# Routing of a mixture-of-experts stage: router logits in four chunks beside the odd steps' up products, the best two experts chosen from logits, counts from sums over 2, 4 and 8 tiles, four steps earlier

## The chip, the core and the metric

The program runs on one core of a Trainium2 chip. Time is the device time of one execution in microseconds (us). The core has TensorE (PE, matrix products; PEld is its loading of weights), VectorE (DVE), ScalarE (ACT), GpSimd (POOL), and SyncE (SP), which here only issues DMAs. Each runs its own list of instructions in order, and they wait for one another by semaphores.

## What is computed

Cross-attention of 2048 rows of 256 values, then a feed-forward layer with a shared expert and seven routed ones, of which each row uses two. The part that the change touches:

```python
out = _swiglu(flat, shared_gate, shared_up, shared_down)
logits = flat @ router_w.T
probs = jax.nn.softmax(logits, axis=-1)
top_vals, top_idx = jax.lax.top_k(probs, TOP_K)                      # TOP_K = 2 of 7
top_vals = top_vals / (top_vals.sum(-1, keepdims=True) + 1e-09)
combine = jnp.sum(jax.nn.one_hot(top_idx, E_ROUTED) * top_vals[..., None], axis=1)
for e in range(E_ROUTED):
    eo = _swiglu(flat, routed_gate[e], routed_up[e], routed_down[e])  # silu(x Wg) * (x Wu) Wd
    routed = routed + combine[:, e:e + 1] * eo
return x + jnp.tanh(g_ffn[0]) * (out + routed)
```

All is float32 and each float32 operand of a product is split into a high and a low part, so a product becomes three (`split3`, L106 to 110: high x high, low x high, high x low).

## The kernel before

The rows are 16 tiles of 128, or 4 chunks of 512. After the attention (to about 727 us) the expert stage runs a list of **steps**, numbered k from 0 (`STEP`, L1587). A unit is 256 rows with one expert; it has eight steps, one for each 128 of the 1024 hidden columns. Units 0 to 6 (kind A, steps 0 to 55) are the shared expert on rows that lie in order. From unit 7 on (step 56), units of kind B (256 rows) and S (128 rows) are the routed experts on gathered rows, and one last unit L is shared again. Each engine has its own loop over all steps, written out by hand, and hangs further work on certain values of k; that sets the order of everything here.

In step k TensorE makes the gate product (6 products of 256 columns) into PSUM bank k % 2 of `gates`, the up product (6) into bank 2 + k % 2, and the down product of step k - 3 (6). ScalarE takes silu of the gate (L1852), VectorE multiplies it with up (`hid`, L1920), ScalarE makes the high part of hid (L1826), VectorE the low part (L1880). TensorE may make gate k when silu k - 2 is done, and up k when hid k - 2 is done.

Around this the early steps carry, for chunks 1 to 3 of the rows: the residual of the attention, its moments and a normalisation on VectorE, transposes of the normalised rows on TensorE (`turn`, L1531, 8 transposes for a chunk), and their high and low parts on ScalarE and VectorE (L1537, L1542).

**The routing.** TensorE makes the logits (`logits`, L1545; for each tile and half of the columns one product of 16 columns and one of 8, L1551 and L1552) in steps 15 and 16, behind the down products. VectorE subtracts the largest logit (step 17), ScalarE takes the exponential (step 18, which needs another table than silu), VectorE normalises (19) and finds the first (20) and second (21) best, by value and then by the lowest number (`best`, L2003). TensorE counts in step 23 how many rows of lower number chose each expert (`count_tokens`, L1796): one product with a triangle of ones for the rows of the tile, and one for every tile, which adds its 128 rows to all later tiles (L1805). VectorE makes of these the units of each expert (steps 24, 25), the places of the rows (26, 27), their shares (28) and the expert of each unit (29).

**The gathering.** GpSimd scatters the normalised rows to their places in DRAM (`scatter`, L2182): 16 indirect DMAs for the lower place of each row, with its share in the row, then 16 for the higher place, once VectorE has copied the second share into the rows (step 42, L1975, which waits till the first 16 have landed). SyncE then loads the rows of unit 7 (L1671; it waits for all 32) between pieces 3 and 4 of that unit's weights, in one queue. TensorE transposes them (`x_transposes`, L1702) in step 53, ahead of gate 54.

## Time and profile before

| | us |
|---|---|
| median of 3 runs (lowest, highest) | 1260.37 (1256.46, 1262.2) |
| the profiled execution | 1258.77 |
| its span in the profile | 1257.0 |
| TensorE busy | 1210.9 |
| VectorE busy | 882.4 |
| ScalarE busy | 684.1 |
| GpSimd busy | 250.9 |

The profile is of one execution. Matrix products overlap in it: each row of TensorE starts before the one ahead of it ends, so what a product costs is the distance between starts. The mean granted clock of the execution was 0.979 of full speed.

### The profile page before, as it was taken

The numbers are of one execution on the slowest core, as the hardware profiler recorded it, in microseconds if no ns is written. First come the engines' busy times: TensorE is split into PE (matmuls) and PEld (weight loads), VectorE is DVE, ScalarE is ACT, GpSimd is POOL, SyncE is SP. The second block draws the span as 40 slices with busy tenths as digits, with TensorE's granted clock in tenths as the row PEclk, the third lists the DMA queues.
The fourth block names the chain that finished last, engine by engine and source line by source line (L and its number), as shares of the span: only waits on it lengthen the run. The fifth ranks groups of instructions, "written<-read, shape, count | busy, mean of one in ns | idle before, by whom it ended". The sixth has DMA issues, their size and how long they took to land.

```text
span 1257.0 us, 19975 instructions
## 1 busy us (share of the span) xinstructions
PE 1210.9 (96%) x7275; PEld 1064.8 (85%) x7275; DVE 882.4 (70%) x1643; ACT 684.1 (54%) x1105; POOL 250.9 (20%) x244
## 2 busy tenths in 40 slices
PE   5999999999999999999999999998999999999996
PEld 3788778887877887788778799998999999999996
DVE  6587754767876566687567783645878888887884
ACT  5676633337665343666453232334767777776772
POOL 3531024400000441000036300064112112112121
PEclk8999989999999999999999997998999999999999
DMA  4200058000001000000121000044677777877764
GB/s 137 93 1 1 1 106 155 1 1 1 1 1 35 1 1 1 1 1 1 68 71 64 1 1 1 1 152 168 200 216 226 234 229 227 238 224 236 239 175 143
DMA packets 61998, 114.75 MB, mean 91 GB/s; under 512 B 5709, under 2 KB 39886, under 8 KB 61902
## 3 DMA queue, kind: packets, MB, share of 16 engines
q1 hardware_dynamic: 53758, 104.26, 27.1%
q0 software_dynamic: 7008, 9.21, 4.0%
q8 instruction: 58, 0.95, 0.3%
q14 instruction: 38, 0.31, 0.1%
q10 hardware_dynamic: 1136, 0.02, 0.0%
HBM read 95.02 MB, written 18.45 MB: 90 GB/s over the span
## 4 chain that ended last, share of the span: by engine, by line
PE 80%; DVE 7%; ACT 5%; issue 3%; DMA 2%; POOL 2%; DVEq 1%; SPq 0%; POOLq 0%; ACTq 0%
PE quad L108 25%; PE quad L109 24%; PE quad L110 24%; POOL expert_in L2182 1%; DVE ring_lo L1115 1%; PE quad L851 1%; ACT E L977 1%; PE quad L867 1%; ACT E L983 1%; DVE racc L1125 1%; ACT ring_hi L972 1%; PE quad L1702 1%; DMA x_rows<-in_x 1%; DMA routed<-y_rows,target 1%; DMA routed_here<-routed 1%
## 5 line engine op out<-in xcount | busy, mean ns | idle before, releaser
L1852 ACT ACTIVATE act_g<-quad 128x256 f32<-128x256 f32 x216 | 83.0, 385 | 177.0 <-PE quad L110 174.9
L1920 DVE TENSOR_TENSOR hid<-act_g,quad 128x256 f32<-128x256 f32 x216 | 90.6, 420 | 88.8 <-PE quad L110 84.7
L108 PE MATMUL quad<-h_hi,a_hi 128*128 128x256 f32 x480 | 139.9, 291 | 5.8 <-DVE a_lo L1368 5.4
L109 PE MATMUL quad<-h_hi,a_lo 128*128 128x256 f32 x480 | 138.0, 288 | 0.0
L110 PE MATMUL quad<-h_lo,a_hi 128*128 128x256 f32 x480 | 137.8, 287 | 0.0
L108 PE MATMUL quad<-ring_hi,v_hi 128*128 128x512 f32 (+1 forms) x312 | 126.6, 406 | 4.4 <-DVE ring_lo L1115 3.3
L2175 POOL DMA_INDIRECT routed<-y_rows,target x38 | 64.8, 1704 | 310.3 <-ACT y_rows L1835 305.4
L1115 DVE TENSOR_TENSOR ring_lo<-E,ring_hi 128x512 fp32r<-128x512 f32 (+1 forms) x156 | 108.2, 733 | 26.0 <-ACT ring_hi L972 25.7
L108 PE MATMUL quad<-h_hi,k_hi 128*128 128x512 f32 (+1 forms) x312 | 124.4, 399 | 0.7 <-DVE mx L1095 0.7
L977 ACT ACTIVATE E<-E,neg_max,key_rstd 128x2048 f32<-128x2048 f32 (+1 forms) x39 | 81.9, 2100 | 78.5 <-DVE neg_max L1104 78.5
L109 PE MATMUL quad<-ring_hi,v_lo 128*128 128x512 f32 (+1 forms) x312 | 123.5, 396 | 0.0
L110 PE MATMUL quad<-ring_lo,v_hi 128*128 128x512 f32 (+1 forms) x312 | 123.1, 394 | 0.0
L109 PE MATMUL quad<-h_hi,k_lo 128*128 128x512 f32 (+1 forms) x312 | 123.0, 394 | 0.0
L110 PE MATMUL quad<-h_lo,k_hi 128*128 128x512 f32 (+1 forms) x312 | 121.9, 391 | 0.0
L1315 POOL TENSOR_TENSOR u_lo<-u_f,u_hi 128x512 fp32r<-128x512 f32 x24 | 39.0, 1646 | 397.5 <-ACT u_hi L988 397.5
L1095 DVE CUSTOM_DVE_ANT_0 E<-quad,rstd_all 128x1024 f32<-128x1024 f32 (+1 forms) x78 | 94.5, 1223 | 26.2 <-PE quad L110 15.7
L972 ACT ACTIVATE ring_hi<-E 128x512 fp32r<-128x512 f32 (+1 forms) x156 | 92.3, 625 | 32.5 <-PE quad L110 31.1
L1368 DVE TENSOR_TENSOR b_lo<-w_raw,b_hi 128x1024 fp32r<-128x1024 f32 x72 | 88.0, 1223 | 19.6 <-ACT b_hi L1365 19.5
L108 PEld LDWEIGHTS quad<-h_hi,a_hi 128*128 128x128 f32 x480 | 94.3, 196 | 6.8 <-issue 5.9
L109 PEld LDWEIGHTS quad<-h_hi,a_lo 128*128 128x128 f32 x480 | 94.2, 196 | 0.0
L110 PEld LDWEIGHTS quad<-h_lo,a_hi 128*128 128x128 f32 x480 | 94.0, 196 | 0.0
L1368 DVE TENSOR_TENSOR a_lo<-w_raw,a_hi 128x1024 fp32r<-128x1024 f32 x66 | 80.7, 1223 | 10.1 <-ACT a_hi L1365 9.6
(287 smaller groups left out, 3346.6 us busy)
## 6 DMA issues: line engine op xcount, KB each, us to landing
w_raw<-in_w SPq DMA_DIRECT2D x138, 512.0 KB, 4.7
expert_in<-zeros SPq DMA_DIRECT2D x2, 2451.0 KB, 25.6
ex_rows<-expert_in SPq DMA_DIRECT2D x16, 258.0 KB, 4.7
racc<-rinv SPq DMA_DIRECT2D x12, 256.0 KB, 3.8
a_raw<-in_w SPq DMA_DIRECT2D x6, 512.0 KB, 4.7
x_rows<-in_x SPq DMA_DIRECT2D x4, 512.0 KB, 9.2
routed<-zeros SPq DMA_DIRECT2D x2, 1024.0 KB, 18.2
routed_here<-routed SPq DMA_DIRECT2D x4, 512.0 KB, 5.5
```

The source lines that it names most:

```text
L108: nc.tensor.matmul(dst, w_hi, m_hi, start=start, stop=False)
L109: nc.tensor.matmul(dst, w_lo, m_hi, start=False, stop=False)
L110: return nc.tensor.matmul(dst, w_hi, m_lo, start=False, stop=stop)
L972: nc.scalar.activation(ring_hi[0:r, n % RING, :], piece(t, c, r), ACT.Copy).then_inc(hi_done, 1)
L977: nc.scalar.activation(tile_of(t, r), tile_of(t, r), ACT.Exp, bias=neg_max[0:r, p:p + 1], scale=g.key_rstd[0:r, t:t + 1], accum_out=zsum[0 ...
L1095: nc.vector.tensor_tensor_reduce(out=E[0:r, :, slot, :], in0=quad[0:r, 2 * h:2 * h + 2, :], in1=rstd_all[0:r, 2 * h * CW:(2 * h + 2) * CW] ...
L1115: nc.vector.tensor_tensor(ring_lo[0:r, n % RING, :], piece(t, c, r), ring_hi[0:r, n % RING, :].bitcast(F32), ALU.subtract).then_inc(lo_don ...
L1315: ins = nc.gpsimd.tensor_tensor(u_lo[c][:, e, :], u_f[c % 2][:, e, :], u_hi[c][:, e, :].bitcast(F32), ALU.subtract)
L1368: nc.vector.tensor_tensor(g.w_lo[w][m][:, cols], raw, g.w_hi[w][m][:, cols].bitcast(F32), ALU.subtract).then_inc(g.w_split[k], 1)
L1852: nc.scalar.activation(act_g[:, k % HIDDEN], gates[:, k % 2, :], ACT.Silu).then_inc(act_done, 1)
L1920: nc.vector.tensor_tensor(hid[:, k % HIDDEN], act_g[:, k % HIDDEN], gates[:, 2 + k % 2, :], ALU.mult).then_inc(hid_done, 1)
L2175: nc.gpsimd.indirect_dma_start(g.sums[:, :], bass.IndirectOffsetOnAxis(ap=target[:, u % 4, i:i + 1], axis=0), y_rows[:, i, :], None, compu ...
```

## The change

The logits of a chunk are made in steps 3, 11, 13 and 15, between the gate and the up product, into the free upper half of the bank that the up product of odd steps uses. The turns, moments and normalisations are each a step earlier, and so are the transposes of chunk 3 of the attention's result. VectorE reads the logits in step 15, ahead of hid, and chooses the best two from the logits less their largest (steps 16, 17); the numbers of the experts are stored less 8, so that the mask and the number come out of one operation. In step 18 it adds `taken` over 2, 4 and 8 tiles, and TensorE counts in step 19 with those sums: one product each adds the left tile, pair, four and eight to its right neighbour, and two give the total. What follows is four steps earlier than before; the softmax's sum and reciprocal now stand in step 24, ahead of the shares, and the second shares are copied in step 38. The exponential is in step 19.

```diff
--- before.py
+++ after.py
@@ -1443,7 +1443,7 @@
     assert g.v_at + 2 * g.v_size - 11 * 1024 >= g.rstd_at + 6 * DH * DFF * 4
     g.set_b_at = (g.e_at + E_HALF - CW * 4, g.e_at, g.ring_at)
     stats = g.tiny("stats", [P, NT, 6])
-    logits_of = high[:, 3, 0:NT * 16].rearrange("p (t e) -> p t e", e=16)
+    logits_of = low[:, 3, UW:UW + NT * 16].rearrange("p (t e) -> p t e", e=16)
     hand = g.hand = Store()
     ld_x = g.semaphores(*(f"ld_x{c}" for c in range(NC)))
     (hand.rows_pe, hand.x1_done, hand.norm_done, hand.cols_pe, hand.hi_done, hand.lo_done, hand.logit_pe
@@ -1544,7 +1544,8 @@
 
     def logits(pe, c):
 
-        pe.wait_ge(hand.lo_done, NC)
+
+        pe.wait_ge(hand.lo_done, c + 1)
         for t in range(c * TPC, (c + 1) * TPC):
             ts = slice(t * P, (t + 1) * P)
             for e in range(DH):
...
@@ -1617,11 +1619,13 @@
...
+    by_number = numbers[:, 0:ROUTED].unsqueeze(1).broadcast_to([P, NT, ROUTED])
     top, spot, is_first, weight, part = (tiny(n, [P, 2, NT]) for n in ("top", "spot", "is_first", "weight", "part"))
+    of2, of4, of8 = (flat(pos[:])[:, i * ROUTED:(i + NT // n) * ROUTED].rearrange("p (t e) -> p t e", e=ROUTED)
+                     for i, n in ((0, 2), (NT // 2, 4), (NT * 3 // 4, 8)))
...
@@ -1636,6 +1640,7 @@
 
     ranks = outs[:, 3, 0:(NT + 1) * ROUTED].rearrange("p (t e) -> p t e", e=ROUTED)
     total = ranks[:, NT, :]
+    LOGITS = (3, 11, 13, 15)
     CONSTS = 8 + 2 * SLOT_UNITS + 3
     routed = g.place("routed_here", [P, NT, D], F32, g.e_at + 6 * CW * 4)
     routed_here = g.semaphores(*(f"routed_here{c}" for c in range(NC)))
@@ -1776,19 +1781,18 @@
                 pe.wait_ge(hid_done, k - 1)
             if f == 0:
                 weights_ready(min(u, END), 1)
+            if k in LOGITS:
+                hand.logits(pe, LOGITS.index(k))
             up_or_gate(k, 2 + k % 2, 1).then_inc(up_pe, 1)
             if k and small(k - 1):
                 turn_hid(k - 1)
             if k >= LAG:
                 down(k - LAG)
-            if k == 2:
+            if k == 1:
                 hand.rows(pe, 3)
-            if k in (9, 11, 13):
-                hand.turn(pe, (k - 7) // 2)
-            if k in (15, 16):
-                hand.logits(pe, 2 * k - 30)
-                hand.logits(pe, 2 * k - 29)
-            if k == 23:
+            if k in (8, 10, 12):
+                hand.turn(pe, (k - 6) // 2)
+            if k == 19:
                 count_tokens()
             if f == (1 if small(k) else 5) and HEAD <= u + 1 < END:
                 x_transposes(u + 1)
@@ -1798,13 +1802,16 @@
             pe.wait_ge(consts, CONSTS)
             pe.wait_ge(taken_done, 1)
             nc.tensor.matmul(ranks[:, 0:NT, :], tri[:], taken[:, :, 0:ROUTED], start=True, stop=False)
-
-            nc.tensor.matmul(total, g.ones[:], taken[:, 0, 0:ROUTED], start=False, stop=False)
-            for t in range(NT):
-                to = NT + 1 if t else NT
-                ins = nc.tensor.matmul(ranks[:, t + 1:to, :], g.ones[:],
-                                       taken[:, t:t + 1, 0:ROUTED].broadcast_to([P, to - t - 1, ROUTED]),
-                                       start=False, stop=(t == NT - 1))
+            by2 = ranks[:, 0:NT, :].rearrange("p (a b) e -> p a b e", b=2)
+            nc.tensor.matmul(by2[:, :, 1, :], g.ones[:], taken[:].rearrange("p (a b) e -> p a b e", b=2)[:, :, 0, 0:ROUTED],
+                             start=False, stop=False)
+            for part, n in ((of2, 2), (of4, 4), (of8, 8)):
+                to = ranks[:, 0:NT, :].rearrange("p (a b c) e -> p a b c e", b=2, c=n)[:, :, 1]
+                left = part.rearrange("p (a b) e -> p a b e", b=2)[:, :, 0, :]
+                nc.tensor.matmul(to, g.ones[:], left.unsqueeze(2).broadcast_to([P, NT // n // 2, n, ROUTED]),
+                                 start=False, stop=(n == 8))
+            for i in range(2):
+                ins = nc.tensor.matmul(total, g.ones[:], of8[:, i, :], start=(i == 0), stop=(i == 1))
             ins.then_inc(rank_pe, 1)
 
         pe.sem_inc(x_cols_pe, HEAD)
@@ -1855,13 +1862,13 @@
             if u == HEAD and f == 5:
                 act.wait_ge(y_added, HEAD)
                 act.sem_inc(y_rows_done, HEAD)
-            if k == 18:
+            if k == 19:
                 act.wait_ge(max_done, 1)
                 nc.scalar.activation(flat(probs[:]), flat(probs[:]), ACT.Exp).then_inc(exp_done, 1)
             if k and not small(k - 1):
                 high(k - 1)
-            if k in (10, 12, 14):
-                hand.high_columns(act, (k - 8) // 2)
+            if k in (9, 11, 13):
+                hand.high_columns(act, (k - 7) // 2)
             if f == (2 if small(k) else 6) and HEAD <= u + 1 < END:
                 x_high(u + 1)
             if piece_at(u, f):
@@ -1917,6 +1924,8 @@
                 weight_piece(nc, a, dve, "low", g, *piece_at(*STEP[k - 1]))
             dve.wait_ge(act_done, k + 1)
             dve.wait_ge(up_pe, k + 1)
+            if k == LOGITS[-1]:
+                take_logits()
             nc.vector.tensor_tensor(hid[:, k % HIDDEN], act_g[:, k % HIDDEN], gates[:, 2 + k % 2, :], ALU.mult
                                     ).then_inc(hid_done, 1)
             if f == (2 if small(k) else 6) and HEAD <= u + 1 < END:
@@ -1929,101 +1938,115 @@
 
             if k == 0:
                 hand.moments(dve, 2)
+            if k == 2:
+                hand.residual(dve, 3)
             if k == 3:
-                hand.residual(dve, 3)
+                hand.moments(dve, 3)
             if k == 4:
-                hand.moments(dve, 3)
+                hand.variance(dve, TPC, NT)
             if k == 5:
-                hand.variance(dve, TPC, NT)
-            if k == 6:
                 hand.root_guess(dve, TPC, NT)
                 hand.root_steps(dve, TPC, NT, 1)
+            if k == 6:
+                hand.root_steps(dve, TPC, NT, 2)
             if k == 7:
-                hand.root_steps(dve, TPC, NT, 2)
+                hand.normalise(dve, 1)
             if k == 8:
-                hand.normalise(dve, 1)
-            if k == 9:
                 hand.normalise(dve, 2)
-            if k == 11:
+            if k == 10:
                 hand.normalise(dve, 3)
-            if k in (10, 12, 14):
-                hand.low_columns(dve, (k - 8) // 2)
+            if k in (9, 11, 13):
+                hand.low_columns(dve, (k - 7) // 2)
+            if k == LOGITS[-1]:
+                below_best()
+            if k == 16:
+                best()
             if k == 17:
-                softmax_max()
-            if k == 19:
-                softmax_norm()
+                second()
+            if k == 18:
+                taken_sums()
             if k == 20:
-                best(0)
-            if k == 21:
-                best(1)
-            if k == 24:
                 units_each()
                 units_spared()
-            if k == 25:
+            if k == 21:
                 units_small()
                 units_up_to()
-            if k == 26:
+            if k == 22:
                 first_places()
-            if k == 27:
+            if k == 23:
                 places()
-            if k == 28:
+            if k == 24:
+                softmax()
                 shares()
-            if k == 29:
+            if k == 25:
                 unit_experts()
-            if k == 42:
+            if k == 38:
                 dve.wait_ge(scattered, 16 * NT)
                 nc.vector.tensor_copy(g.xn[:, :, D + 1], g.share[:, 1, :]).then_inc(high_shares, 1)
 
 
-        def softmax_max():
+        def take_logits():
             dve.wait_ge(hand.logit_pe, NC)
-            nc.vector.memset(probs[:, :, ROUTED:8], -1.0)
             nc.vector.tensor_copy(probs[:, :, 0:ROUTED], hand.logits_of[:, :, 0:ROUTED])
             dve.drain()
             nc.vector.tensor_tensor(probs[:, :, 0:ROUTED], hand.logits_of[:, :, 8:8 + ROUTED], probs[:, :, 0:ROUTED],
                                     ALU.add)
+
+        def below_best():
+
             dve.drain()
             nc.vector.reduce_max(row[:], probs[:, :, 0:ROUTED], AX.X)
             dve.drain()
-            nc.vector.tensor_tensor(probs[:, :, 0:ROUTED], probs[:, :, 0:ROUTED], wide(row[:]), ALU.subtract
+            nc.vector.tensor_tensor(probs[:, :, 0:ROUTED], probs[:, :, 0:ROUTED], wide(row[:]), ALU.subtract)
+
+        def number_of_first(k, value, level):
+
+
+            nc.vector.scalar_tensor_tensor(pos[:, :, 0:ROUTED], value, level, by_number, ALU.is_ge, ALU.mult)
+            dve.drain()
+            nc.vector.tensor_reduce(row[:], pos[:, :, 0:ROUTED], AX.X, ALU.min)
+            dve.drain()
+            nc.vector.tensor_tensor(chosen[k], by_number, wide(row[:]), ALU.is_equal)
+            dve.drain()
+
+        def best():
+
+            dve.wait_ge(consts, CONSTS)
+            dve.drain()
+            number_of_first(0, probs[:, :, 0:ROUTED], 0.0)
+            nc.vector.scalar_tensor_tensor(past[:, :, 0:ROUTED], chosen[0], -3e38, probs[:, :, 0:ROUTED],
+                                           ALU.mult, ALU.add)
+
+        def second():
+
+            dve.drain()
+            nc.vector.tensor_reduce(probs[:, :, ROUTED], past[:, :, 0:ROUTED], AX.X, ALU.max)
+            dve.drain()
+            nc.vector.tensor_tensor(past[:, :, 0:ROUTED], past[:, :, 0:ROUTED], wide(probs[:, :, ROUTED]), ALU.subtract
                                     ).then_inc(max_done, 1)
-
-        def softmax_norm():
-
-            valid = probs[:, :, 0:ROUTED]
+            dve.drain()
+            number_of_first(1, past[:, :, 0:ROUTED], 0.0)
+            nc.vector.tensor_tensor(taken[:, :, 0:ROUTED], chosen[0], chosen[1], ALU.add)
+
+        def taken_sums():
+
+            few = taken[:, :, 0:ROUTED]
+            for to in (of2, of4, of8):
+                dve.drain()
+                two = few.rearrange("p (a b) e -> p a b e", b=2)
+                ins = nc.vector.tensor_tensor(to, two[:, :, 0, :], two[:, :, 1, :], ALU.add)
+                few = to
+            ins.then_inc(taken_done, 1)
+
+        def softmax():
+
             dve.wait_ge(exp_done, 1)
-            nc.vector.reduce_sum(row[:], valid, AX.X)
-            dve.drain()
-            nc.vector.reciprocal(g.ny[:], row[:])
...
-
-        def best(k):
-
...
-            if k == 0:
-                dve.wait_ge(consts, CONSTS)
-            nc.vector.reduce_max(top[:, k, :], valid, AX.X)
-            dve.drain()
-            nc.vector.tensor_tensor(pos[:, :, 0:ROUTED], valid, wide(top[:, k, :]), ALU.is_equal)
-            nc.vector.scalar_tensor_tensor(pos[:, :, 0:ROUTED], number, 8.0, pos[:, :, 0:ROUTED], ALU.subtract, ALU.mult)
...
+            nc.vector.reduce_sum(row[:], probs[:, :, 0:ROUTED], AX.X)
+            dve.drain()
+            nc.vector.reciprocal(top[:, 0, :], row[:])
+            dve.drain()
+            nc.vector.tensor_tensor(top[:, 1, :], probs[:, :, ROUTED], top[:, 0, :], ALU.mult)
+            dve.drain()
...
@@ -2184,7 +2207,7 @@
         for e in range(8):
-            nc.gpsimd.memset(numbers[:, e:e + 1], float(e)).then_inc(consts, 1)
+            nc.gpsimd.memset(numbers[:, e:e + 1], float(e - 8)).then_inc(consts, 1)
```

**TensorE, the logits.** Before, at the end of step 15: the last down products (`a_hi`, `a_lo` with numbers 113 and 116 are the shared expert's down weights, 111 and 114 gate, 112 and 115 up), then the first of 32 products of the logits in a row (`rw` is the router's matrix).

```order
L108 MATMUL quad<-a_hi_113,hid_hi 128x256
L109 MATMUL quad<-a_hi_113,hid_lo 128x256
L110 MATMUL quad<-a_lo_116,hid_hi 128x256
L1551 MATMUL quad<-rw,h_hi 128x16
L1552 MATMUL quad<-rw,h_lo 128x8
L1551 MATMUL quad<-rw,h_hi 128x16
L1552 MATMUL quad<-rw,h_lo 128x8
```

After, the end of step 10 and the start of step 11: down products, the eight transposes of chunk 2, the gate product of step 11, then the first of the 16 products of chunk 1.

```order
L109 MATMUL quad<-a_hi_113,hid_lo 128x256
L110 MATMUL quad<-a_lo_116,hid_hi 128x256
L1531 MATMUL quad<-ident,xn 128x128 x8
L108 MATMUL quad<-h_hi,a_hi_111 128x256
L109 MATMUL quad<-h_hi,a_lo_114 128x256
L110 MATMUL quad<-h_lo,a_hi_111 128x256
L108 MATMUL quad<-h_hi,a_hi_111 128x256
L109 MATMUL quad<-h_hi,a_lo_114 128x256
L110 MATMUL quad<-h_lo,a_hi_111 128x256
L1552 MATMUL quad<-rw,h_hi 128x16
L1553 MATMUL quad<-rw,h_lo 128x8
```

The logits have moved from the end of two steps into the middle of four, half as many at a time, and stand one gate product behind a turn.

**TensorE, the count.** Before, in step 23, behind the down products (`tri` is the triangle, `ones` the matrix of ones, `taken` is 1 for both experts chosen):

```order
L110 MATMUL quad<-a_lo_116,hid_hi 128x256
L1800 MATMUL quad<-taken,tri 128x112
L1802 MATMUL quad<-taken,ones 128x7
L1805 MATMUL quad<-taken,ones 128x105 x2
L1805 MATMUL quad<-taken,ones 128x98
...
L1805 MATMUL quad<-taken,ones 128x14
L1805 MATMUL quad<-taken,ones 128x7
L108 MATMUL quad<-h_hi,a_hi_111 128x256
```

After, in step 19 (`pos` holds the sums over tiles):

```order
L110 MATMUL quad<-a_lo_116,hid_hi 128x256
L1804 MATMUL quad<-taken,tri 128x112
L1806 MATMUL quad<-taken,ones 128x8x7
L1811 MATMUL quad<-pos,ones 128x4x14
L1811 MATMUL quad<-pos,ones 128x2x28
L1811 MATMUL quad<-pos,ones 128x56
L1814 MATMUL quad<-pos,ones 128x7 x2
L108 MATMUL quad<-h_hi,a_hi_111 128x256
```

Seventeen products that follow the one with the triangle have become six.

**VectorE, the choice.** Before, from hid of step 20 on:

```order
L1920 TENSOR_TENSOR hid<-act_g,quad 128x256
L1880 TENSOR_TENSOR hid_lo<-hid,hid_hi 128x256
L2010 TENSOR_REDUCE top<-probs 128x16
L2012 TENSOR_TENSOR pos<-probs,top 128x16x7
L2014 SCALAR_TENSOR_TENSOR pos<-numbers,pos 128x16x7
L2016 TENSOR_REDUCE c_ssq<-pos 128x16
L2018 TENSOR_SCALAR c_ssq<-c_ssq 128x16
L2020 TENSOR_TENSOR chosen<-numbers,c_ssq 128x16x7
L2023 SCALAR_TENSOR_TENSOR probs<-chosen,probs 128x16x7
L1920 TENSOR_TENSOR hid<-act_g,quad 128x256
L1880 TENSOR_TENSOR hid_lo<-hid,hid_hi 128x256
```

After, from the low part of step 14 to step 16:

```order
L1887 TENSOR_TENSOR hid_lo<-hid,hid_hi 128x256
L1990 COPY probs<-quad 128x16x7
L1992 TENSOR_TENSOR probs<-quad,probs 128x16x7
L1929 TENSOR_TENSOR hid<-act_g,quad 128x256
L1887 TENSOR_TENSOR hid_lo<-hid,hid_hi 128x256
L1998 TENSOR_REDUCE c_ssq<-probs 128x16
L2000 TENSOR_TENSOR probs<-probs,c_ssq 128x16x7
L1929 TENSOR_TENSOR hid<-act_g,quad 128x256
L1887 TENSOR_TENSOR hid_lo<-hid,hid_hi 128x256
L2005 SCALAR_TENSOR_TENSOR pos<-probs,numbers 128x16x7
L2007 TENSOR_REDUCE c_ssq<-pos 128x16
L2009 TENSOR_TENSOR chosen<-numbers,c_ssq 128x16x7
```

The reading of the logits now stands ahead of hid of step 15, and the work of the choice is one or two operations shorter for each expert and lies four to five steps earlier.

## Rows read from the trace of the kernel before

**Rows 1.** The page: busy time of the engines.

```profile
PE 1210.9 (96%) x7275; PEld 1064.8 (85%) x7275; DVE 882.4 (70%) x1643; ACT 684.1 (54%) x1105; POOL 250.9 (20%) x244
```

**Rows 2.** Waits of TensorE: who waited for whom, us in total, times, longest.

```profile
PE quad L108 <- DVE b_lo L1368: 5.4, 3, 1.8
...
PE quad L1702 <- DMA ex_rows<-expert_in: 4.2, 1, 4.2
...
PE quad L1800 <- DVE taken L2026: 0.6, 1, 0.6
...
PE quad L108 <- DVE hid L1920: 0.4, 1, 0.4
```

**Rows 3.** Stretch: us, TensorE busy (records), granted clock, DMA share, GB/s.

```profile
766.74:783.74 17.00, 17.00 (x81) 0.50 0.00 1
```

**Rows 4.** TensorE in order of time: start, duration; first logits, ends of two steps.

```profile
763.82 0.26 PE L1551 MATMUL quad<-rw,h_hi 128*128 128x16 f32 x1
763.93 0.25 PE L1552 MATMUL quad<-rw,h_lo 128*128 128x8 f32 x1
...
785.04 0.28 PE L108 MATMUL quad<-h_hi,a_hi 128*128 128x256 f32 x1
...
787.18 0.28 PE L108 MATMUL quad<-h_hi,a_hi 128*128 128x256 f32 x1
```

**Rows 5.** Small products of the attention in the chain, and stretches around such.

```profile
219.25 1.68 PE quad L851 x16
...
620.18 3.62 PE quad L867 x32
...
216.00:286.00 70.00, 70.00 (x330) 1.00 0.00 1
...
623.50:626.50 3.00, 3.00 (x9) 0.50 0.00 0
```

**Rows 6.** TensorE in order of time: the count, idle time in brackets.

```profile
796.50 0.45 PE L1800 MATMUL quad<-taken,tri 128*128 128x112 f32 x2 [0.56 <-DVE taken L2026]
...
796.93 3.72 PE L1805 MATMUL quad<-taken,ones 128*128 128x105 f32 x32
800.51 0.36 PE L108 MATMUL quad<-h_hi,a_hi 128*128 128x256 f32 x1
```

**Rows 7.** VectorE in order of time: step 21 begins.

```profile
793.42 0.42 DVE L1920 TENSOR_TENSOR hid<-act_g,quad 128x256 f32<-128x256 f32 x1
793.76 0.42 DVE L1880 TENSOR_TENSOR hid_lo<-hid,hid_hi 128x256 fp32r<-128x256 f32 x1
794.09 0.26 DVE L2010 TENSOR_REDUCE top<-probs 128x16 f32<-128x112 f32 x1
794.43 0.28 DVE L2012 TENSOR_TENSOR pos<-probs,top 128x112 f32<-128x112 f32 x1
```

**Rows 8.** GpSimd: first scatter of each sixteen; chain: the last scatter, the rows' load.

```profile
817.43 1.25 POOL L2182 DMA_INDIRECT expert_in<-xn,place_of  x1 [100.53 <-DVE xn L2052]
...
842.71 0.95 POOL L2182 DMA_INDIRECT expert_in<-xn,place_of  x1 [4.71 <-DVE xn L1975]
...
864.60 2.53 DMA expert_in<-xn,place_of
...
867.14 2.72 DMA ex_rows<-expert_in
```

**Rows 9.** TensorE in order of time: step 53's transposes, start of unit 7.

```profile
870.00 1.09 PE L1702 MATMUL quad<-ident,ex_rows 128*128 128x128 f32 x4 [4.21 <-DMA ex_rows<-expert_in]
...
877.40 0.34 PE L108 MATMUL quad<-h_hi,b_hi 128*128 128x256 f32 x1
```

**Rows 10.** ScalarE in order of time: silu of step 24, weights of unit 7.

```profile
801.56 0.39 ACT L1852 ACTIVATE act_g<-quad 128x256 f32<-128x256 f32 x1 [4.37 <-PE quad L110]
...
872.00 1.06 ACT L1365 ACTIVATE b_hi<-w_raw 128x1024 fp32r<-128x1024 f32 x1 [8.99 <-DMA w_raw<-in_w]
```

**Rows 11.** Stretch behind one of the six waits for weights: columns as in rows 3.

```profile
971.50:974.50 3.00, 3.00 (x17) 0.50 0.86 204
```

23 lines of the change are left out of this document (5 added, 18 removed).

## The prediction

> **What bounds the kernel.** The page's busy times come first: TensorE works 1210.9 of 1257.0 us [rows 1]. So a change pays only where TensorE waits or runs slowly. The list of what TensorE waited for comes next: in the expert stage it names the DMA of the gathered rows (4.2 us, once), `taken` of VectorE (0.6), `hid` (0.4), and the splitting of weights (5.4 for `b_lo` and as much for `a_lo`, six waits of 1.8 further on) [rows 2]. Last the stretches with the granted clock, for what no wait shows: from 766.74 to 783.74 TensorE is busy all the time, but at 0.50 of full speed, 1.2 of 2.4 GHz [rows 3]. In order of time the router's 64 small products lie in and just ahead of that stretch. A normal step takes 2.145 us (785.04 to 787.18) for 18 products of 256 columns, 0.119 each [rows 4]. I count what TensorE does beyond that.
>
> The profiled execution took 1258.77 us, 1.77 more than its span and 1.60 below the median of three runs, 1260.37. The sum starts from 1258.77.
>
> **Term A, the logits: 7.8 us.** Before, 32 small products end step 15 and 32 end step 16. At full clock they start 0.11 us apart (763.82, 763.93). From 763.82, the third of them, to 785.04, where step 18 ends, stand 62 small and 54 large ones: 21.2 us. At full clock it would be 62 x 0.111 + 54 x 0.119 = 13.3 [rows 3, 4]. So 7.9 us are the clock's alone. After, the same 64 come in four bursts of 16 (1.8 us each) in steps 3, 11, 13 and 15. Does such a burst bring the clock down? The nearest rows: 16 products of one column in 1.7 us, eight times in two stretches of the attention (one shown, the other alike), both at 1.00 throughout; 32 of them, 3.6 us from 620.2 on, left it at 0.50 [rows 5]. I go by the rows that have 16. Two more changes between small and large products cost 0.1. The ends are 7.8 gained and some 4 lost (rival 3 goes further).
>
> **Term B, the count: 2.9 us.** Before: 0.56 waiting, 0.43 for two products, and 32 records of the sums over ever fewer columns in 3.58 us, 0.112 each: 4.57 [rows 6]. After, seven products make 14 records: 14 x 0.112 = 1.6, 1.7 with the change of operands. The wait goes if VectorE is in time. It counts at step 19 what `taken_sums` has ready in step 18. On VectorE hid and its low part take 0.34 and 0.33 from start to start, an operation of the routing with its drain 0.34 [rows 7]. Step 15: take_logits 0.67, the pair 0.67, two more 0.65, together 2.0; step 16: 0.67 + four operations 1.4 = 2.1; step 17: 0.67 + six 2.0 = 2.7; step 18: 0.67 + three short ones 0.8. VectorE enters step 18 0.6 us late and is ready 2.1 us after the up products; TensorE has four groups of six products before the count, 2.9 us. So the wait goes; if it stays B is 2.4.
>
> **Term C, the gathered rows: 6.9 us.** The chain ahead of the first routed unit: shares in step 28; GpSimd scatters from 817.43; it then stands 4.7 us until VectorE has copied the second shares in step 42, and scatters on from 842.71; the last scatter starts at 864.60 and lands 2.5 us later; the rows are fetched in 2.7; TensorE, free at 865.8, starts on them at 870.00 [rows 8, 9]. With the idle time the clock fell: from 870.00 to 877.40 are 7.4 us, for four transposes (0.4 at full clock) and 36 large products (4.3). So 4.2 + 7.4 - 4.7 = 6.9 us are to be had.
>
> Do the rows come in time? Step 24 begins at 801.56 before [rows 10], after at 801.56 - 7.8 - 2.9 = 790.9. The first scatters come 817.43 - (801.56 + 4 x 2.145) = 7.3 us after step 28 begins. After, the same work sits in step 24, with the softmax's three operations more (1.0) and the add of the shared output no longer a step ahead (0.7 less): 790.9 + 7.6 = 798.5. The sixteen take 20.6 us (pattern of one each 1.27), to 819, and are landed by 821.6. The second copy moves from step 42 to 38: 842.71 - 801.56 - 4 x 2.145 = 32.6 us after step 24 begins, plus 0.3 for term D: 823.8, so the first scatters hold it up no more than before. Even with all the old 27.3 us (842.71 to 870.00) the rows are there at 851.1. TensorE is free for them at 865.8 - 7.8 - 2.9 + 0.3 = 855.4. Slack 4.3 us: this much may go wrong in the routing before C shrinks, and then by the microsecond.
>
> SyncE's queue has two pieces of weights behind those rows; ScalarE waited 9.0 us for one, until 872.00, 2.0 after the rows [rows 10]. After, it is there at 853; ScalarE gets to it at about 852.6 and TensorE three steps later. Nothing lost.
>
> **Term D, VectorE late: minus 0.3.** Before, the routing of steps 27 and 28 made hid so late that TensorE waited 0.4 [rows 2]. After, step 24 has the 1.0 of the softmax more and enters 0.7 less late. Bounds: 0.4 gained, 3 lost.
>
> **Costed at nothing.** The transposes of chunk 3 stand in step 1, up to 0.9 us sooner than before; the list of waits has none for h_new in this stage, so the end is 0.7, and I take 0. Turns, moments and normalisations move together; turn 3 in step 12 needs the low columns of step 11, ready at about the same 2.9 us, since the shared add now stands ahead of them: 0 to 0.3. ScalarE's two table changes for the exponential move from step 18 to 19, where the count's 1.7 us on TensorE cover them. The choice has two operations fewer each time, which nobody waits for. Behind 877.4 the program is as before and moves as a whole, its scatter-adds, loads of weights and the last stores with it. The six waits of 1.8 stay; the clock fell behind two of them, for 3 us and a little each (one shown), and kept 1.00 behind four [rows 11]. Which ones do may change from run to run at 1.6 us each, plus or minus 3 on any one number.
>
> **Sum.** 7.8 + 2.9 + 6.9 - 0.3 = 17.3; 1258.8 - 17.3 = 1241.5. As the median lay above the profiled run, I forecast 1242.
>
> **The rivals.**
> 1. *The clock falls at the new bursts too.* Steps 10 and 11, and 12 and 13, make: turn 0.87 us, six large products 0.71, burst 1.8. If transposes hold the clock no better than small products do, 2.7 of these 3.4 us are weak; before, the clock fell 3 us after the first small product. A fall lasts 3 us and, with a burst at half speed behind it, up to 7, so it costs 1.6 to 3.4. Two of them: 1242 + 3 to 7 = 1245 to 1249. Against it: the eight bursts at 1.00 [rows 5]. Chance 0.15.
> The Trainium skill, "TensorE: Matmul & The Clock Gate", Part 4: PE-mode transpose, says that the full clock "doesn't engage for transpose-mode (it doesn't count as PE-busy the same way)". By that rule the time is rival 1's. No run here shows it so far: the turns of before stand alone among large products.
> 2. *The rows come late, or VectorE holds TensorE up.* Step 24 is the fullest of the routing; if it overruns by 6 to 10 us, or TensorE waits for hid or `taken` in several steps, 2 to 6 us of C and B go: 1244 to 1248. For it: three of the four steps 15 to 18 are full or over (2.0, 2.1, 2.7 of 2.145). Against: 4.3 us of slack. Chance 0.08.
> 3. *Slower: the clock stays down from burst to burst.* The burst of step 3 brings it down, those of 11, 13 and 15 hold it, as the second 32 held it before. Then some ten steps run at half (1.7 lost in each), and three turns and four bursts lose 9 more: 26 us; 1241 + 26 = 1267. It makes the kernel slower from 17.3 us lost, 35 us at half clock. Against: [rows 5] again. Chance 0.02.
> 4. *It does not do what it says:* the rows are waited for as before, since something else than the routing's step sets them, and the logits gain only part: 1250. Chance 0.02.
>
> The new bank of the logits is that of the odd steps' up products. VectorE reads it ahead of hid in step 15, while TensorE is two steps from writing it: hid is 0.7 late once, and TensorE wants it only two steps later (4.29 less the up product's 0.71 and its own 0.4).
>
> **How the numbers follow.** Forecast, 1238 to 1245: 0.73; rival 1: 0.15; rival 2: 0.08; rivals 3 and 4: 0.02 each. Eight in ten reach over most of rivals 1 and 2: 1237 to 1248.5. Below 0.5% (6.3 us, to 1254.1) a measurement cannot tell a change from none. Faster 0.94, same 0.04, slower 0.02.
>
> **What would show it.** A: the clock at 1.00 in steps 3 to 17. B: 14 records of count products, no idle time ahead. C: no DMA ahead of the transposes of the gathered rows, full clock behind. D: one wait for hid, under 1 us. The forecast is wrong if 0.50 stands between steps 3 and 17, if a wait for `ex_rows` is left, or if waits for hid or `taken` come to over 2 us.

## The result, and the profile after

| us | before | after |
|---|---|---|
| median, lowest to highest | 1260.7 (1256.46 to 1262.2, 4 runs) | 1249.55 (1247.18 to 1250.79, 4 runs) |
| the profiled execution | 1258.77 | 1249.31 |
| ratio, 95% interval | | 0.9908 (0.989 to 0.9926) |

The changed kernel is 11.2 us faster. The forecast was 1242 and its range ended at 1248.5, so the sign was right and the size was not: 17.3 us were promised. The difference is clearly above 0.5%.

I cut both profiled executions at two places: the first gate product of the expert stage, and the first product of unit 7 (the end of [rows 9]). Between them lies all that the change touches.

| us | to the first gate | gate 0 to unit 7 | unit 7 to the end | sum |
|---|---|---|---|---|
| before | 727.73 | 149.67 | 381.37 | 1258.77 |
| after | 730.19 | 132.71 | 386.41 | 1249.31 |
| difference | +2.5 | -17.0 | +5.0 | -9.5 |

So the changed stretch gained 17.0 us, nearly the 17.3 of the sum. The program behind it has the same instructions and the same waits, and took 5.0 us more. The attention ahead of it took 2.5 us more in this one execution; in a second profile of the same kernel it took 727.83 and has no part in the matter.

The page's busy times, after:

```profile
PE 1203.2 (96%) x7253; PEld 1057.7 (85%) x7253; DVE 882.0 (71%) x1640; ACT 684.2 (55%) x1105; POOL 248.2 (20%) x244
```

The waits of TensorE, after (who waited for whom, us in total, times, longest):

```profile
PE quad L108 <- DVE b_lo L1368: 5.5, 3, 1.8
PE quad L108 <- DVE a_lo L1368: 5.4, 3, 1.8
...
PE quad L108 <- DVE hid L1929: 1.4, 1, 1.4
```

Against [rows 1], TensorE is busy 7.7 us less, though it makes nearly the same products. The shorter count is 2.5 of it (22 records fewer); most of the rest is the clock, which was at half for 46.6 us in this execution and for 55.5 in that of before. Against [rows 2], `ex_rows` and `taken` are gone, the six waits of 1.8 are there as before, and the wait for `hid` has grown from 0.4 to 1.4.

The granted clock by stretches, after. The columns are length, TensorE busy (records), clock, DMA share, GB/s:

```profile
734.00:774.00 40.00, 40.00 (x343) 1.00 0.01 2
774.00:782.00 8.00, 8.00 (x69) 1.00 0.00 0
782.00:862.00 80.00, 78.64 (x661) 1.00 0.37 122
...
957.00:959.50 2.50, 2.50 (x15) 0.55 0.88 208
1004.80:1007.80 3.00, 3.00 (x17) 0.54 1.00 254
1052.80:1055.80 3.00, 3.00 (x17) 0.51 1.01 227
1100.80:1103.80 3.00, 3.00 (x16) 0.50 1.00 256
1148.80:1151.80 3.00, 3.00 (x16) 0.50 1.02 234
```

The first three rows answer [rows 3]: full clock over all four bursts of logits, the count and the gathered rows. The last five answer [rows 11]: the clock is at half, 1.2 GHz, behind the second, third, fourth, fifth and sixth of the six waits. Before, it was so behind the second [rows 11] and the sixth only, as the same view of the kernel before shows:

```profile
974.90:1159.00 184.10, 176.91 (x1501) 1.00 0.78 232
1159.30:1162.30 3.00, 3.00 (x16) 0.50 0.91 218
```

Here are two of the waits of the kernel after in the timeline of TensorE (start, duration, idle time ahead):

```profile
956.25 0.36 PE L108 MATMUL quad<-h_hi,b_hi 128*128 128x256 f32 x1 [1.82 <-DVE b_lo L1368]
...
1004.03 0.36 PE L108 MATMUL quad<-h_hi,a_hi 128*128 128x256 f32 x1 [1.82 <-DVE a_lo L1368]
```

From one wait to the next it takes 46.5 us where the clock stays up (909.73 to 956.25) and 47.8 to 48.1 where it fell (956.25 to 1004.03): a fall costs 1.3 to 1.6 us. Three more falls are some 4.3 us. The end of the program, where the clock falls in both kernels, had 9.1 us at half instead of 7.7, which is 0.7. Together 5.0, the whole loss behind unit 7.

### The profile page after: what moved, and what is told of

Same layout as the page of the kernel before. It is cut to its first block, busy times and chain, and to the rows that moved or that the text cites. A ratio compares the mean times of both kernels' runs of the same rounds, so it can differ in the third digit from the quotient of the medians.

```text
span 1247.2 us, 19932 instructions
## 1 busy us (share of the span) xinstructions
PE 1203.2 (96%) x7253; PEld 1057.7 (85%) x7253; DVE 882.0 (71%) x1640; ACT 684.2 (55%) x1105; POOL 248.2 (20%) x244
## 4 chain that ended last, share of the span: by engine, by line
PE 83%; DVE 6%; ACT 5%; issue 3%; DMA 2%; DVEq 1%; POOLq 0%; POOL 0%; SPq 0%; ACTq 0%
PE quad L108 26%; PE quad L109 26%; PE quad L110 26%; DVE ring_lo L1115 1%; PE quad L851 1%; ACT E L977 1%; PE quad L867 1%; ACT E L983 1%; DVE racc L1125 1%; ACT ring_hi L972 1%; PE quad L1707 1%; DMA routed<-y_rows,target 1%; DMA routed_here<-routed 1%; PE quad L859 1%; PE quad L423 0%
## 5 line engine op out<-in xcount | busy, mean ns | idle before, releaser
L1115 DVE TENSOR_TENSOR ring_lo<-E,ring_hi 128x512 fp32r<-128x512 f32 (+1 forms) x156 | 108.3, 732 | 27.3 <-ACT ring_hi L972 26.9
L1095 DVE CUSTOM_DVE_ANT_0 E<-quad,rstd_all 128x1024 f32<-128x1024 f32 (+1 forms) x78 | 94.5, 1223 | 28.1 <-PE quad L110 15.7
L1368 DVE TENSOR_TENSOR b_lo<-w_raw,b_hi 128x1024 fp32r<-128x1024 f32 x72 | 88.0, 1222 | 10.7 <-ACT b_hi L1365 10.6
L108 PE MATMUL quad<-h_hi,b_hi 128*128 128x256 f32 x288 | 82.5, 287 | 5.5 <-DVE b_lo L1368 5.5
```

The source lines that it names most:

```text
L108: nc.tensor.matmul(dst, w_hi, m_hi, start=start, stop=False)
L1095: nc.vector.tensor_tensor_reduce(out=E[0:r, :, slot, :], in0=quad[0:r, 2 * h:2 * h + 2, :], in1=rstd_all[0:r, 2 * h * CW:(2 * h + 2) * CW] ...
L1115: nc.vector.tensor_tensor(ring_lo[0:r, n % RING, :], piece(t, c, r), ring_hi[0:r, n % RING, :].bitcast(F32), ALU.subtract).then_inc(lo_don ...
L1368: nc.vector.tensor_tensor(g.w_lo[w][m][:, cols], raw, g.w_hi[w][m][:, cols].bitcast(F32), ALU.subtract).then_inc(g.w_split[k], 1)
```

## The experiments

The theory after the result (F): the change gained what it should in its own stage, and the clock took 5 us back at the six waits of 1.8, whose falls do not stay the same when the program ahead moves. The rivals: the five falls of that profile are chance of one execution (N); the missing microseconds are a cost of the change itself that the cut hides, such as a slower start of the stage (S); or the traffic of the scatters, which now comes some 16 us sooner, does something to what follows (G).

**The two kernels again** (no edit).

> The kernel before, unchanged, for a second profile. Theory F (the clock falls behind the six waits of 1.8 us differently in the two kernels): its stage from unit 7 to the end has 1 to 3 falls again, as the first profile had 2, and the mean clock of its runs lies at or below 0.980. Rival N (the falls are drawn anew in every run, the same on average in both kernels): the number of falls differs freely, 0 to 5. Time 1257 to 1262 by both.

> The kernel after, unchanged, for a second profile. Theory F: 4 or 5 falls at the six waits again, stage from unit 7 on 386 us as in the first, head (gate of step 0 to unit 7) 132.7. Rival N: 1 to 5 falls, and over the runs the mean time is 16.6 us below before but for chance. Rival S (another cost, in the stage of attention or at the start, came with the change): the gate of step 0 starts 2 to 3 us later than before in this profile too.

Measured: 1259.17 (1254.44 to 1263.95, 12 runs) and 1245.26 (1243.44 to 1247.0, 5 runs; ratio 0.9882, 0.9859 to 0.9905). Their profiles: 727.18 + 149.77 + 381.58, and 727.83 + 132.70 + 386.31. The head (gate 0 to unit 7) gained 17.1 again and the tail lost 4.7 again. Before had falls at waits 2 and 6 again, after at waits 2 to 6 again. So the five falls are not chance of one execution; that the kernel before has always two is not shown by this: two of the versions below have its routing and four falls (ScalarE's piece first, and the logits alone). The start is within 0.7 us (727.18 and 727.83), and S falls. Of the two medians of the kernel after, 1249.55 and 1245.26, the second lies within the range; over all nine executions the mean is 1247.2, against 1260.1 for 61 executions of the kernel before beside the experiments.

**ScalarE's piece of the next weights first, on each kernel.** In the step ahead of such a wait ScalarE has other work in front of the piece of weights.

```diff
+            early = f == LAG and small(k)
+            if early:
+                weight_piece(nc, a, act, "high", g, *piece_at(u, f))
             if f == LAG and HEAD < u <= END:
                 take_y_rows(u - 1)
...
-            if piece_at(u, f):
+            if piece_at(u, f) and not early:
```

> The kernel before, but in the last step of each small unit ScalarE makes the high part of the weight piece ahead of the shared-out rows (y_rows), not behind them. The six waits of 1.8 us shrink to 0.3 to 1.1 us each, and no fall of the clock stands behind them. Against before: 6 x 0.7 to 1.5 = 4 to 9 us from the waits and 2 falls x 1.7 us: 1250 to 1255. By theory F and rival N alike.

> The kernel after with the same edit as the last. Theory F: it gains the waits and five falls x 1.7 us, so more than the last run gained on before, and against that run it stands where the prediction put the change, 16 to 17 us below: 1234 to 1238. Rival N: the same. Rival S: the difference between this run and the last stays at 11 us, 1239 to 1244.

Measured: 1260.3 (12 runs) and 1248.76 (6 runs; 0.9897, 0.9872 to 0.9922). The edit did not do what it was for: all six waits stayed at 1.8. VectorE's instructions in the first of the two show why (start, duration, idle time ahead):

```profile
967.33 0.42 DVE L1883 TENSOR_TENSOR hid_lo<-quad,hid_hi 128x256 fp32r<-128x256 f32 x1 [0.72 <-ACT hid_hi L1826]
967.67 1.21 DVE L1368 TENSOR_TENSOR b_lo<-w_raw,b_hi 128x1024 fp32r<-128x1024 f32 x1
```

`b_lo` stands behind `hid_lo`, which waits for a `hid_hi` that ScalarE makes after other work; the earlier high part of the weights is of no use to it. As controls the pair still counts: the same six waits, with falls at waits 2, 3, 4 and 6 on the kernel before, and at all six on the kernel after.

**The piece first on both engines.** The same, and on VectorE:

```diff
+            held = f == 0 and k >= 2 and small(k - 1)
-            if k >= 2 and small(k - 2):
+            if k >= 2 and small(k - 2) and not held:
                 low(k - 2)
             if k and piece_at(*STEP[k - 1]):
                 weight_piece(nc, a, dve, "low", g, *piece_at(*STEP[k - 1]))
+            if held:
+                low(k - 2)
```

> The kernel before with the weight piece first on both engines at the end of a small unit: ScalarE makes its high part ahead of y_rows, VectorE its low part ahead of the low part of hid. The six waits of 1.8 us shrink to about 1.0 and no fall of the clock follows them. Theory F (the clock falls 5 or 6 times behind these waits in the kernel after and 2 or 3 times in the kernel before, 1.7 us each): gain 6 x 0.8 + 2.3 x 1.7 = 9 us, 1251. Rival N (the same number of falls in both on average, 3 to 4): gain 10 to 12 us, 1249.

> The kernel after with the same edit. Theory F: gain 6 x 0.8 + 5.5 x 1.7 = 14 us, 1232 to 1234, and 16.5 us below the run e5, as the prediction's sum has it for the change (17.3, less 0.7 for VectorE). Rival N: gain 10 to 12. Rival S (something in the attention): the distance to e5 stays at 11 to 15.

Measured: 1248.01 (1245.23 to 1250.87, 6 runs; 0.9898, 0.9878 to 0.9918) and 1232.83 (1231.62 to 1235.75, 5 runs; 0.9777, 0.9756 to 0.9798). The waits in the second of the two:

```profile
PE quad L108 <- DVE a_lo L1368: 2.1, 3, 0.7
PE quad L108 <- DVE b_lo L1368: 2.1, 3, 0.7
```

And TensorE's stretch over all six of them:

```profile
905.00:1180.00 275.00, 270.84 (x2294) 1.00 0.82 239
```

Each wait is 0.7, and over 275 us the clock does not fall once, with a DMA share of 0.82. That is the test of G: with the scatters as early as in the kernel after and the traffic as dense, there is no fall once the waits are short, so the traffic alone does not bring the clock down. The tail went from 386.31 to 372.46, which is 13.9: six waits shorter by 1.1 make 6.7, and five falls of 1.3 to 1.6 make the rest. On the kernel before the tail gained 9.7, six times 1.1 and two falls, and came to 371.66, so that the two tails differ by 0.8 us in place of 5. With falls out of play at the waits, the change is worth 15.2 us (1248.01 to 1232.83), against 11.2 and 13.9 with them. That is less than the 16.5 expected: in the profile of the kernel before with short waits the head was 145.64, as the clock behind the logits was down for less time there. The 1248.01 is also nearer to N's 1249 than to F's 1251, so that time does not tell the two apart; the falls in the profiles do. The version with both is faster than either kernel, 2.2% below before.

**The logits by chunk alone**, on the kernel before, its turns and low columns where they were, the read of the logits in step 17. The choice and all the rest stay.

```diff
+            if k in LOGITS:                      # (3, 11, 13, 15)
+                hand.logits(pe, LOGITS.index(k))
...
-            if k in (15, 16):
-                hand.logits(pe, 2 * k - 30)
-                hand.logits(pe, 2 * k - 29)
```

> The kernel before with the logits alone moved: by chunk in steps 3, 11, 13, 15, in the new bank, read ahead of hid of step 17. Term A: no fall of the clock from step 3 to 18, the head (step 0 to unit 7) shorter by 7.8 us if nothing else changes, but the wait for the gathered rows stays 4.2 and the fall behind it too: head 141.9 instead of 149.7. Rival (the clock falls at bursts too): head above 144. Time by theory F, with the falls at the six waits open, 1252 to 1256.

Measured: 1262.1 (12 runs; 1.0021, 1.0004 to 1.0038), and head 150.71 in the profiled execution, which with 1267.07 is the slowest of the twelve. No gain at all, where 7.8 were expected. The first products of three bursts in TensorE's timeline:

```profile
758.52 0.25 PE L1551 MATMUL quad<-rw,h_hi 128*128 128x16 f32 x1 [0.97 <-DVE h_lo L1542]
...
768.34 0.25 PE L1551 MATMUL quad<-rw,h_hi 128*128 128x16 f32 x1 [1.05 <-DVE h_lo L1542]
...
778.06 0.25 PE L1551 MATMUL quad<-rw,h_hi 128*128 128x16 f32 x1 [0.97 <-DVE h_lo L1542]
```

And TensorE's stretches behind them:

```profile
760.50:764.00 3.50, 3.50 (x19) 0.54 0.02 5
771.00:774.50 3.50, 3.50 (x19) 0.51 0.00 0
781.50:784.50 3.00, 3.00 (x16) 0.50 0.03 5
```

With the turns a step later than in the kernel after, TensorE waited 1.0 for the low columns ahead of three bursts, and behind three of them the clock fell. In the kernel after there is no wait ahead of a burst, and none fell. The same 16 small products kept the full clock without a wait ahead, and lost it with a wait of a microsecond ahead. Such a wait alone did not do it either: the wait of 1.4 for `hid`, ahead of large products, left the clock at full in all six profiles that have it (the two of after, and on that kernel ScalarE's piece first, all six waits short, the old count and one wait short). My expectation took the chunks for free of the turns' place; these parts of the change are not separable, and term A needs both.

**The routing four steps later**, from the units of each expert on (steps 24 to 29 and 42 instead of 20 to 25 and 38), all else as after.

```diff
-            if k == 20:
+            if k == 24:
                 units_each()
...
-            if k == 38:
+            if k == 42:
                 dve.wait_ge(scattered, 16 * NT)
```

> The kernel after with all that follows the count (units, places, softmax and shares, experts, second copy) four steps later again, where it stood before. Term C: the wait of 4.2 us for the gathered rows and the slow clock behind it are back, head longer than after by 6.9 less the 1 us that VectorE held TensorE up: 138 to 140 instead of 132.7. Theory F says besides that with this wait there the six later waits see 2 or 3 falls again instead of 5 or 6, so that the time is only 0 to 3 us above that of after. If the number of falls does not follow the wait for the rows, it is 5 to 7 us above.

Measured: 1253.84 (1249.87 to 1257.11, 6 runs; 0.9943, 0.9921 to 0.9966), head 139.55. Its list of TensorE's waits has this again:

```profile
PE quad L1707 <- DMA ex_rows<-expert_in: 4.4, 1, 4.4
```

The wait for the rows is back at 4.4, and one stretch at half clock behind it (860 to 863.4): 6.85 us more head than after, which is the size of term C (6.9). It is not made up as in the kernel before: the stretch at half clock was half as long (3.4 for 6.8), and TensorE waited another 0.9 us for the low part of the gathered rows ahead of unit 7. The falls at the six waits were three (1, 2 and 6) instead of five, so in this profile, 1250.05, part of it came back behind. But that is the second fastest of the six executions: the median is 6.6 us above the mean of the kernel after, where I expected 0 to 3 if the falls follow the wait for the rows, and 5 to 7 if they do not. So that they follow it is not borne out.

**The old count**, on the kernel after: behind the product with the triangle the 17 of before, in place of the six.

```diff
-            for part, n in ((of2, 2), (of4, 4), (of8, 8)):
...
+            for t in range(NT):
+                to = NT + 1 if t else NT
+                ins = nc.tensor.matmul(ranks[:, t + 1:to, :], g.ones[:], ...
```

> The kernel after with the 17 old products of the token count in place of the seven new ones; everything else as after. Term B says the new ones save 32 records against 14, 18 x 0.112 = 2.0 us, 2.4 at most with the fewer changes of operands, and that they do nothing else. So between the gate of step 19 and that of step 20 TensorE takes 2.0 to 2.4 us more, no wait is seen ahead of the count, and the head (first gate of the expert stage to the first product of the first routed unit) is 132.7 + 2.0 to 2.4 = 134.7 to 135.1. Rival: the count is hidden (TensorE waits later for something else, the rows for instance, that does not move); then the head stays 132.7. Of the six waits of 1.8 us: everything behind the count stands 2 us later, as one number; if a fall of the clock drags the next with it, four to six falls come again, if their number is the change's doing by chance of position alone, anything from 2 to 6. Time: 1247 to 1252.

Measured: 1248.63 (1247.12 to 1252.64, 4 runs), head 135.18: 2.5 us more. That is the products' part of term B, seen in full at the end of the stage. Nothing hides it. My 2.0 had left out the four records ahead of the 32: the old count makes 36 and the new one 14, and 22 x 0.112 is 2.5. The falls at the waits were five, at 1, 3, 4, 5 and 6.

**The softmax in step 22** instead of 24, on the kernel after.

> The kernel after with the three VectorE operations of the softmax in step 22, which had room, instead of ahead of the shares in step 24. If they are what makes hid late in step 24, TensorE's wait for hid falls from 1.4 to 0.4 or less and the head from 132.7 to 131.7. Rival, the late start of the units in step 20 (the table load of ScalarE for the next silu, behind the gate) is what carries over from step to step: then at least 1.0 of the wait is left and the head is 132.4 to 132.7. Time by either 1244 to 1249, not to be told apart.

Measured: 1247.12 (1246.61 to 1247.37, 4 runs), head 132.95. The wait for hid, in TensorE's timeline, is now two:

```profile
795.60 0.39 PE L108 MATMUL quad<-h_hi,a_hi 128*128 128x256 f32 x1 [0.59 <-DVE hid L1929]
...
798.66 0.39 PE L108 MATMUL quad<-h_hi,a_hi 128*128 128x256 f32 x1 [0.66 <-DVE hid L1929]
```

1.25 in place of 1.36, one and two steps sooner. That is the rival's side, at least 1.0 of the wait left, and the head did not shrink, but grew by 0.25, which neither expected. It is not the softmax's place that costs; that VectorE enters these steps late from step 20 on is argued.

**One of the six waits short**, the second, on the kernel after; the edit of both engines for that unit alone (`and u == HEAD + 5`, `u == HEAD + 6`).

> The kernel after with the piece of the next weights put ahead of other work on ScalarE and VectorE at the second of the six waits alone, where it goes from 1.8 to 0.7 us; the other five stay. The clock fell at waits 2 to 6 in both profiles of the kernel after. If each fall stands for itself, four are left (3 to 6), and the time is 1245 to 1247. If a fall is what brings the next one about (they came 47.6 to 48 us apart, one after the other), the chain is cut at the second: at least one or two of waits 3 to 6 keep the full clock, two or three falls are left, and the time is 1241 to 1245.

Measured: 1242.5 (1241.67 to 1243.36, 4 runs; 0.9856, 0.9837 to 0.9874). TensorE's stretches from the first wait to the fourth, and behind the last three:

```profile
905.97:1044.00 138.03, 134.09 (x1134) 1.00 0.81 235
...
1044.90:1047.90 3.00, 3.00 (x18) 0.54 1.01 227
1092.90:1095.90 3.00, 3.00 (x17) 0.51 0.87 203
1141.00:1144.00 3.00, 3.00 (x16) 0.50 0.98 234
```

The fall at the third wait went too, although that wait is 1.8 as ever (997.79, 1.81). Three are left, and the tail is 3.8 us shorter (386.41 to 382.57): 1.1 of the wait and two falls of 1.4. So a wait of the same length lost its fall by what was changed ahead of it. That each fall causes the next is not shown by it: three falls lay within both expectations, though the time, 1242.5, lies in the range of the chain (1241 to 1245) and not in that of separate falls (1245 to 1247).

**All six short and the softmax in step 22.**

> The kernel after with the pieces ahead at all six waits (1232.8 us by itself) and the softmax in step 22. The waits of 0.7 let no clock fall there. If the softmax's place is worth 1.0 us this comes to 1231 to 1232.5 and the head to 131.7; by the rival (late start carried over from step 20) to 1232.5 to 1233.5 and 132.5. Either is faster than both kernels by over 12 us.

Measured: 1235.89 (1232.61 to 1236.56, 5 runs; 0.9789, 0.9771 to 0.9808), head 132.93, no fall at the waits. That is 3 us above the short waits alone (1232.83) and above both expectations. In the two profiles head and tail are within 0.5 us, and 3.0 more lie ahead of the first gate (730.71 against 727.72), in the attention's own falls. Nothing speaks for moving the softmax, so the version with the short waits alone stays the better one.

**What stays open** is why the kernel after loses at five of six waits and the kernel before at two to four. Over the profiles with waits of 1.8, the clock fell at 12 of 24 waits with the routing of before (the two of before, one with the piece first, one with the logits alone) and at 26 of 30 with the routing of after (2 of after, the piece first, the old count, the softmax in step 22). With the routing four steps later and with one wait short it was three of six and three of five. At a wait of 0.7 it fell in none of 19. In all eleven profiles, behind a fall the clock fell at the next wait of 1.8 in 27 of 33 cases, and behind such a wait without a fall in 14 of 20: too close to call it a chain. The old count, which moves all that follows 2.5 us later, changed at which waits the clock fell (the first and not the second), and not at how many. No version moved the six waits and left all else as it was.

## Why the prediction was wrong

**What bounds the kernel**: right. The gain is where TensorE waited, ran slowly or has fewer products to make.

**Term A, 7.8 us**: the clock stayed up, as forecast, and the size was read from one execution. Two products of the burst of step 15 in TensorE's timeline, after:

```profile
770.82 0.26 PE L1552 MATMUL quad<-rw,h_hi 128*128 128x16 f32 x1
770.93 0.25 PE L1553 MATMUL quad<-rw,h_lo 128*128 128x8 f32 x1
```

0.11 apart as at full clock in [rows 4]. From gate 0 to the silu of step 24 it took 73.83 before and 62.95 after, 10.9 less, where A and B together said 10.7. But the kernel before does not always lose so much: behind its logits the clock was at half for 17, 17, 14 and 7 us in the four profiles that have them so (the two of before, and those with the piece first and with the short waits). The profiled run from which I took A is one of the two dearest, and the second profile of before happened to be the other: that the head gained 17.0 and 17.1, so near to 17.3, is in part luck. The mean head of the four is 148.4, which makes the gain 15.7. The forecast went by the rows with 16 small products, and the version with the logits alone shows what it left out: such a burst kept the clock where TensorE did not wait ahead of it, and lost it three times of three where it did. Over the whole program, waits behind unit 7 included, the time lost to the clock (span times one less the mean clock) fell from 26.9 us in the mean of 61 executions to 19.1 in that of nine: 7.8, where A and the slow clock of C were to give 10.5. As it holds the falls behind unit 7 too, it does not size A by itself.

**Rival 1 and the rule on transposes**: neither showed. Steps 10 and 11, and 12 and 13, put a turn, a few large products and a burst close together, at 1.00 throughout (734.00 to 774.00 above). The Trainium skill, "TensorE: Matmul & The Clock Gate", Part 4: PE-mode transpose, says that the full clock "doesn't engage for transpose-mode"; by it two falls were to come here, 3 to 7 us by the forecast's estimate. This case's trace does not bear it out: the head was 132.7 in both profiles, with no fall. Each turn is 0.87 us among other products; longer runs of transposes were not tried.

**Term B, 2.9 us**: right. The count after, in TensorE's timeline, with VectorE's sums ahead of it:

```profile
781.22 0.44 DVE L2037 TENSOR_TENSOR pos<-pos 128x28 f32<-128x28 f32 x2
```

```profile
782.02 0.37 PE L1804 MATMUL quad<-taken,tri 128*128 128x112 f32 x2
782.23 0.34 PE L1806 MATMUL quad<-taken,ones 128*128 128x56 f32 x2
782.40 0.83 PE L1811 MATMUL quad<-pos,ones 128*128 128x56 f32 x6
783.07 0.57 PE L1814 MATMUL quad<-pos,ones 128*128 128x7 f32 x4
783.50 0.36 PE L108 MATMUL quad<-h_hi,a_hi 128*128 128x256 f32 x1
```

14 records, no idle time, 1.48 us from start to next start, against 4.57 worked out from [rows 6], wait included; I had said 1.7. The sums are ready at 781.66, 0.36 ahead of need. The old count put back cost 2.5, where the term had 2.3 of the products and 0.6 of the wait.

**Term C, 6.9 us**: right. GpSimd and TensorE in order of time, after:

```profile
801.37 1.25 POOL L2205 DMA_INDIRECT expert_in<-xn,place_of  x1 [82.00 <-DVE xn L2075]
...
826.66 0.95 POOL L2205 DMA_INDIRECT expert_in<-xn,place_of  x1 [4.71 <-DVE xn L1985]
...
845.87 0.96 POOL L2205 DMA_INDIRECT expert_in<-xn,place_of  x1 [0.30 <-issue]
...
858.17 0.60 PE L1707 MATMUL quad<-ident,ex_rows 128*128 128x128 f32 x4
...
862.90 0.28 PE L108 MATMUL quad<-h_hi,b_hi 128*128 128x256 f32 x1
```

SyncE's loads of the rows, by the tile `ex_rows` (ns min, median, max; first and last start), and how long they take to land:

```profile
L1676 SPq DMA_DIRECT2D ex_rows<-expert_in x3: 332/382/391, 848.6 to 870.0; - x3
...
DMA to landing us min/median/max: 2.8/3.9/4.7
```

As in [rows 8] GpSimd has its first sixteen, stands for 4.71, and goes on. The first load, which is the one that unit 7 needs, is issued at 848.6 and lands 2.8 us later, at 851.4. The transposes start at 858.17 without a wait, and unit 7 begins 4.73 later instead of 7.4 [rows 9]. The slack is 6.8; I had 4.3. From the silu of step 24 to unit 7 it took 6.1 us less than before, with the 1.0 of term D against it, so C is 7.0 in this pair. The steps put four later brought back 6.85.

**Term D, minus 0.3**: mis-sized. It was minus 1.0: TensorE waits 1.36 for `hid` at 800.83, against 0.4 before, and I had said under 1. What I costed at nothing may be part of it. Of ScalarE's two table changes only the first is covered by the count; the second waits for the next gate, as its timeline shows:

```profile
784.54 1.28 ACT L1859 ACT_TABLE_LOAD   x1 [1.37 <-PE quad L110]
785.83 0.39 ACT L1859 ACTIVATE act_g<-quad 128x256 f32<-128x256 f32 x1
```

The load waits for the gate product as the silu does (1.37 idle ahead of it), so the silu of step 20 comes 1.3 late, and `hid` with it, and VectorE starts the units' work late by as much. That the lateness carries over to step 24 is argued from the order; the softmax moved out of step 24 shows only that it is not the softmax's place. The size missed, 0.7 us, is the smaller part of the error.

**Behind 877.4**: here the prediction failed. It said that the program there "is as before and moves as a whole", that the six waits stay with the clock falling behind two of them, and that changes of which ones are plus or minus 3 on a single number, with a mean of none. The waits and their lengths did stay. But the clock fell at five of them in both profiles of the kernel after, and at two in both of before. In this pair it was 5 us to the bad side, and the largest single error: 17.0 gained, 5.0 given back. Two was not the kernel before's fixed number either: four profiles with its routing and these waits had 2, 2, 4 and 4 falls, five with the new routing 5, 5, 6, 5 and 5. In the mean that is 2.2 falls more, at 1.3 to 1.6 us each some 3 us, an estimate from few profiles. With the 1.6 that the head gained less in the mean (15.7 for 17.3) it accounts for about the whole distance between the 17.3 forecast and the 12.9 between the means, 1260.1 and 1247.2. Why the falls are more with the new routing stays open. With two falls at present four more could come, at 1.3 to 1.6 us each; the forecast's own case then reaches from 1242 to 1247 or 1248 by the falls alone, and the range beyond 1250 with the rest. The start varies besides: 726.4 to 731.4 in the twelve profiles and the two of this pair; in the first profile of after 2.5 of it stood against me.

**The other rivals**: rival 2's slack held, rival 3's clock from burst to burst did not come, and rival 4 neither, though its 1250 is closest to the median; the mechanism it names (rows waited for as before) is absent.

## What to carry to other kernels

A gain worked out in one stage is only as good as the stage behind it: where that has short waits that sometimes bring the clock down, count all of them at risk, not the ones that fell in the profile at hand, and run the shorter wait (0.7 for 1.8 here) with it. It was worth some 13 us for a few lines, as much as the change itself. A loss to the clock that is read off one execution wants a second execution before it goes into a sum: 17, 14 and 7 us at half were all the same logits, made in the same order. And a burst of 16 small products that cost no clock when TensorE came to it working was followed by a fall three times of three when it came to it from a wait of one microsecond, in the one profile that has that.

## What the runs showed of the hardware that was not expected

The same 1.8 us of idle time was followed by TensorE's clock going from 2.4 to 1.2 GHz or was not, and what came before it seems to matter: at 12 of 24 waits in one order of the work ahead and at 26 of 30 in another, and a wait shortened at one place took away the fall at the next, 46 us on. At 0.7 it never did, in 19 waits. A wait of 1.4 ahead of large products never did, in six profiles; one of 1.0 ahead of 16 small products did, three times of three. The stretch from gate 0 to unit 7, where the clock does not fall in the kernel after, took 132.69 to 132.71 in five profiles with this order of the work; the same stretch with the order of before, where it does fall, took 145.64 to 149.77 in four. Over 61 executions of the kernel before, 1253.68 to 1263.95 us, the time lost to the clock lay between 20.0 and 30.3 us, and the longer ones are in the main those that lost more.
